# The last feed-forward stage of a four-layer transformer block as one program, with its second bias added to the residual rows by GpSimd

## The chip, the cores and the metric

The kernel runs on one core of a Trainium2 chip. The metric is the device time of one execution in microseconds (us), as the median of several runs; lower is better. All data are float32 unless a name says otherwise.

## What is computed

The reference applies four layers to x of shape (4, 512, 256). Each adds a gated attention and a gated feed-forward part to the residual x. The change touches only the last step, the feed-forward part of layer 3:

```
def _L3_ffn_ref(x, W1, b1, W2, b2):
    def _ternary(w):
        scale = jnp.maximum(jnp.mean(jnp.abs(w)), 1e-08)
        w_t = jnp.clip(jnp.round(w / scale), -1.0, 1.0)
        return w + jax.lax.stop_gradient(w_t - w)
    h = jnp.einsum('bsd,fd->bsf', x, _ternary(W1)) + b1
    h = jax.nn.gelu(h, approximate=False)
    return jnp.einsum('bsf,df->bsd', h, _ternary(W2)) + b2

x = x + jnp.tanh(g_ffn[3]) * _L3_ffn_ref(_layernorm(x), W1, b1, W2, b2)
```

x has 2048 rows of 256, W1 is 1024 x 256, W2 is 256 x 1024. Both weights are rounded to -1, 0 or 1 after a division by their mean absolute value.

## The kernel before

The residual stays in the on-chip memory as the tile `resid` (`c.X`): 128 partitions x 16 row tiles x 256, four tiles to a batch. `build` runs eight stages one after the other. A stage is made of blocks: a block holds one program for each engine, and all engines meet at its end before the next block begins. After each stage `end_stage` (L79) has a block of its own in which GpSimd clears the stage's semaphores one by one (L83). After the last stage `store` (L3254) sends all 16 tiles of `resid` to memory as one transfer of 2 MB and waits for it.

The stage in question, `layer3_ffn`, ran in these blocks:

- `start_loads` (L434): SyncE's queue issues the loads of W1 and b1, ScalarE's those of W2 and b2 (L439).
- `normalise` (L115): VectorE takes row statistics of 16 tiles (L121, L124, L126), ScalarE the square root (L161), VectorE the reciprocal (L129) and the normalised rows `XN` (L145). TensorE transposes them (L180) and ScalarE copies them to `XNT` (L167).
- `finish_loads` (L445): SyncE waits until the loads are there.
- The rounding (L2354): VectorE sums the absolute values of W1 and of W2 (L2360). TensorE adds the sums of the partitions (L2375). Then VectorE works out both scales (L2362, L2363) and makes four passes over each weight (L2366, L2367, L2368, L2370), W1 first.
- The products (L2379): TensorE's order is written out by hand as up(0), up(1), down(0), up(2), down(1), up(3), down(2), down(3). `up(n)` (L2388) has 8 column groups of batch n, each of two 512-column products; ScalarE turns each group into `hid` with Gelu (L2417). `down(n)` (L2399) has 4 row tiles, each of eight 256-column products and a ninth (L2401) that adds b2: a product of a row of ones with b2, over a single partition. VectorE adds each tile, times tanh of the gate, to its rows of the residual (`add_scaled`, L187).

A float32 product stands in the trace as two matrix instructions and two weight loads.

Of the kernel before, what the change touches and what calls it, by code (L numbers as in the profile page):

```python
# [22 lines left out]
P = 128  # L23
# [2312 lines left out]
def layer3_ffn(c, w):  # L2336
    nc = c.nc
    nf = FF3 // P
    with ExitStack() as ctx:
        sb = lambda n, shape, dt=F32: c.sb(ctx, "f3_" + n, shape, dt)  # L2340
        W1, W2 = sb("W1", [P, DK * FF3]), sb("W2", [P, nf * D])
        b1, b2 = sb("b1", [P, nf]), sb("b2", [1, D])
        hid = sb("hid", [P, 2, nf, S])
        c.XNT = sb("XNT", [P, DK, T])
        weights = start_loads(c, "f3", [(W1[:, :], w["W1_T"].rearrange("p k n -> p (k n)")),
                           (W2[:, :], w["W2_T"].rearrange("p k n -> p (k n)")),
                           (b1[:, :], w["b1_cols"]), (b2[:, :], w["b2"].rearrange("(a n) -> a n", a=1))])
        layernorm(c, ctx, "f3_ln", placed=True)
        finish_loads(c, weights)
        with ExitStack() as early:  # L2350
            rounded = c.sb(early, "f3_rounded", [P, 2, DK * FF3])
            tot, scale = c.sb(early, "f3_tot", [P, 2]), c.sb(early, "f3_scale", [P, 2])
            v, summed = Tally(c.sem("f3_w_dve")), c.sem("f3_summed")
            with nc.Block() as block:  # L2354
                @block.vector
                def _(dve):
                    def then(ins):
                        dve.wait_ge(v.sem, v.mark(ins))
                    for i, Wt in enumerate((W1, W2)):
                        then(dve.tensor_reduce(tot[:, i:i + 1], Wt[:, :], X_AXIS, ALU.add, apply_absolute_value=True))  # L2360
                    dve.wait_ge(summed, 1)
                    then(dve.tensor_scalar(scale[:, :], c.PS[:, 0, 0:2], 1.0 / (D * FF3), 1e-8, ALU.mult, ALU.max))  # L2362
                    then(dve.reciprocal(scale[:, :], scale[:, :]))  # L2363
                    for i, Wt in enumerate((W1, W2)):
                        R = rounded[:, i, :]
                        then(dve.tensor_scalar(R, Wt[:, :], scale[:, i:i + 1], MAGIC, ALU.mult, ALU.add))  # L2366
                        then(dve.tensor_scalar(R, R, -MAGIC, 1.0, ALU.add, ALU.min))  # L2367
                        then(dve.scalar_tensor_tensor(out=R, in0=R, scalar=-1.0, in1=Wt[:, :], op0=ALU.max,  # L2368
                                                      op1=ALU.subtract))
                        then(dve.tensor_tensor(Wt[:, :], Wt[:, :], R, ALU.add))  # L2370

                @block.tensor
                def _(pe):
                    pe.wait_ge(v.sem, 2)
                    pe.matmul(c.PS[:, 0, 0:2], c.ones[:, :], tot[:, :], start=True, stop=True).then_inc(summed, 1)  # L2375
        s = {k: c.sem("f3_" + k) for k in ("made", "gelu", "out", "added")}
        W1v = W1[:, :].rearrange("p (k n) -> p k n", k=DK)
        W2v = W2[:, :].rearrange("p (k n) -> p k n", k=nf)
        with nc.Block() as block:  # L2379
            @block.tensor  # L2380
            def _(pe):
                def up(n):
                    for f in range(nf):
                        i = n * nf + f
                        if i >= 4:
                            pe.wait_ge(s["gelu"], i - 3)
                        for k in range(DK):
                            mm = pe.matmul(c.PS[:, i % 4, :], W1v[:, k, f * P:(f + 1) * P],  # L2388
                                           c.XNT[:, k, n * S:(n + 1) * S], start=(k == 0), stop=(k == DK - 1))
# [19 lines left out]
            @block.scalar  # L2409
            def _(act):  # L2410
                for n in range(B):
                    for f in range(nf):
                        i = n * nf + f
                        act.wait_ge(s["made"], i + 1)
                        if n >= 2 and f == 0:
                            act.wait_ge(s["out"], QT_B * (n - 1))
                        act.activation(hid[:, n % 2, f, :], c.PS[:, i % 4, :], ACT.Gelu, bias=b1[:, f:f + 1])\  # L2417
                           .then_inc(s["gelu"], 1)

            @block.vector  # L2420
            def _(dve):
                for i in range(NT):
# [987 lines left out]
```

## Time and profile before

| What | Value |
|---|---|
| median of 3 runs | 2190.39 us (2186.9 to 2190.84) |
| the profiled execution's own time | 2207.02 us |
| span of the profile, first to last instruction | 2205.2 us |
| instructions | 28753 |
| busy: TensorE, VectorE, ScalarE, GpSimd | 82%, 41%, 22%, 14% of the span |
| mean granted TensorE clock | 0.856 of full speed |

The span is what the instructions of the profiled execution cover; its own time is 1.8 us more, and it is 0.8% above the median of the runs without a profile. The shares are means over eight stages. The last stage takes only the stretch from about 2032 us to the end, some 8% of the span, and is to be read from its own rows.

### The profile page before, as it was taken

To read this page: it belongs to the slowest core of one execution; us is meant where nothing else is said; L and a number is where in the kernel's file an instruction comes from. 1 tells how busy PE (TensorE), PEld (TensorE's weight loads), DVE (VectorE), ACT (ScalarE), POOL (GpSimd) and SP (SyncE) were. 2 spreads that over 40 slices of the span, in tenths; PEclk is the share of its full clock that TensorE was granted. 3 is DMA by queue.
4 is the path that set the end of the run, shared out by engine and by line. 5 is a ranking of instruction groups with operands and counts; after the bars stand their busy time and mean duration, and the time that the engine had idled before them with its cause. 6 is when DMAs were issued, how large, how long until landed. Compare 5 with 4: busy or idle time off the path is not lost. (4 is left out here: it accounts for less than half of the span.)

```text
span 2205.2 us, 28753 instructions
## 1 busy us (share of the span) xinstructions
PE 1797.7 (82%) x9697; PEld 1087.2 (49%) x9698; DVE 903.7 (41%) x3616; ACT 492.6 (22%) x993; POOL 309.6 (14%) x254
## 2 busy tenths in 40 slices
PE   7888698994687875988699999735998499997598
PEld 4355554552233754555344444533665155664365
DVE  4999131222411134253536665371232413663400
ACT  2111431110211011242324444200110122331210
POOL 2775420002001000000201110001000410000000
PEclk7899799997767777899659999757999695999799
DMA  8200530111200000000401000352332300001001
GB/s 228 70 1 1 174 131 10 43 38 57 95 1 0 0 35 1 0 1 1 133 1 44 21 20 1 136 186 103 117 117 86 105 0 1 2 2 39 0 0 38
DMA packets 72318, 112.53 MB, mean 51 GB/s; under 512 B 7685, under 2 KB 52708, under 8 KB 70212
## 3 DMA queue, kind: packets, MB, share of 16 engines
q1 hardware_dynamic: 64382, 91.42, 12.8%
q0 software_dynamic: 4096, 11.54, 1.7%
q10 hardware_dynamic: 3718, 8.00, 1.1%
q8 instruction: 70, 1.15, 0.2%
q14 instruction: 52, 0.43, 0.1%
HBM read 92.44 MB, written 18.50 MB: 50 GB/s over the span
## 5 line engine op out<-in xcount | busy, mean ns | idle before, releaser
L1912 DVE CUSTOM_DVE_ANT_0 a_junk<-PS,a_masks 128x128 f32<-128x128 f32 (+3 forms) x256 | 115.6, 488 | 110.5 <-PE PS L1788 108.2
L187 DVE SCALAR_TENSOR_TENSOR resid<-PS,tanh_gates,resid 128x256 f32<-128x256 f32 x96 | 46.2, 483 | 271.3 <-PE PS L2401 119.6
L1987 ACT ACTIVATE a_PT<-PS,a_pen_cols 128x512 f32<-128x512 f32 (+3 forms) x256 | 120.8, 523 | 154.3 <-PE PS L1805 154.3
L1788 PE MATMUL PS<-a_KS,a_QS 32*128 32x512 f32 (+3 forms) x512 | 141.2, 543 | 13.6 <-DVE a_neg_max L1912 11.6
L1802 PE MATMUL PS<-a_QS,a_KS 32*128 32x128 f32 (+3 forms) x512 | 115.0, 527 | 0.0
L615 DVE CUSTOM_DVE_ANT_0 a_products<-PS,a_near 128x128 f32<-128x128 f32 x512 | 110.5, 285 | 7.2 <-PE PS L794 7.0
L1788 PEld LDWEIGHTS PS<-a_KS,a_QS 32*128 32x128 f32 x512 | 60.1, 206 | 75.9 <-DVE a_neg_max L1912 50.1
L2229 DVE CUSTOM_DVE_ANT_0 a_junk<-PS,a_masks 128x144 f32<-128x144 f32 x256 | 68.3, 304 | 68.2 <-PE PS L2135 67.8
L2757 POOL DMA_INDIRECT f_c_got<-expert_out,f_place x32 | 31.3, 979 | 416.1 <-PEq L2753 407.0
L2135 PE MATMUL PS<-a_KS,a_QS 32*128 32x144 f32 x512 | 86.4, 375 | 3.6 <-DVE a_neg_max L2229 2.8
L2658 PE MATMUL PS<-f_W,f_e_hidT 128*128 x368 | 83.3, 379 | 0.9 <-DVE f_e_hidT L2723 0.9
L2288 ACT ACTIVATE a_PT<-PS 128x288 f32<-128x288 f32 (+1 forms) x128 | 51.4, 402 | 107.9 <-PE PS L2154 107.9
L2150 PE MATMUL PS<-a_QS,a_KS 32*128 32x144 f32 (+1 forms) x512 | 73.3, 366 | 0.0
L2135 PEld LDWEIGHTS PS<-a_KS,a_QS 32*128 32x128 f32 x512 | 55.3, 210 | 36.5 <-DVE a_neg_max L2229 21.3
L2658 PEld LDWEIGHTS PS<-f_W,f_e_hidT 128*128 128x128 f32 x368 | 68.2, 190 | 9.9 <-issue 1.6
L2388 PE MATMUL PS<-f_XNT,f_W 128*128 128x512 f32 x128 | 58.7, 619 | 15.5 <-PEq L2354 15.5
L794 PE MATMUL PS<-a_QW,a_qcT 96*128 96x512 f32 x128 | 64.3, 643 | 6.9 <-DVE a_scores L615 6.2
L871 POOL TENSOR_TENSOR a_terms<-a_near,a_probs 128x2048 f32<-128x2048 f32 x16 | 58.1, 3632 | 51.6 <-DVE a_probs L635 51.6
L2077 PE MATMUL PS<-a_ctxT,a_Wk 128*128 128x512 f32 x64 | 29.2, 619 | 41.4 <-DMA a_ctxT<-in_ctx_T_dram 41.4
L739 PE MATMUL PS<-a_WVO,a_attT 128*128 128x256 f32 x256 | 59.4, 386 | 0.0
L2399 PE MATMUL PS<-f_W,f_hid 128*128 128x256 f32 x256 | 59.2, 384 | 0.0
L2711 DVE TENSOR_TENSOR f_e_hid<-PS,f_e_act_h 128x512 f32<-128x512 f32 x23 | 15.9, 691 | 104.0 <-ACT f_e_act_h L2685 104.0
(467 smaller groups left out, 3584.8 us busy)
## 6 DMA issues: line engine op xcount, KB each, us to landing
f_e_brow<-in_L_ffn_b_dram SPq DMA_DIRECT2D x23, 512.0 KB, 4.0
f_W<-in_L_ffn_W_dram SPq DMA_DIRECT2D x8, 1024.0 KB, 11.9
f_e_xr<-expert_in SPq DMA_DIRECT2D x46, 128.0 KB, 2.1
expert_out<-f_e_y SPq DMA_DIRECT2D x46, 128.0 KB, 1.7
f_Wg<-in_L_ffn_gate_w_dram SPq DMA_DIRECT2D x2, 2048.0 KB, 15.0
f_Wu<-in_L_ffn_up_w_dram SPq DMA_DIRECT2D x2, 2048.0 KB, 20.3
f_Wd<-in_L_ffn_down_w_dram SPq DMA_DIRECT2D x4, 1024.0 KB, 13.7
a_KS<-in_ctx_key_slots_dram SPq DMA_DIRECT2D x4, 1024.0 KB, 7.1
```

The source lines that it names most:

```text
L615: last = dve.tensor_tensor_reduce(unused[:, n % 2, FAR * h + j - 1, :], PS[:, g, h * P:(h + 1) * P], near[:, t, j, :], 1.0, 0.0, ALU.mult, ...
L739: mm = pe.matmul(bank, attT[:, t % 2, m, :], WVO[:, m, :], start=False, stop=(m == H // 2 - 1))
L794: pe.matmul(PS[:, g, :], qcT[:, t * P:(t + 1) * P], QW[:, 4 * g:4 * g + 4, :], start=True, stop=True).then_inc(s["q_made"], 1)
L1788: pe.matmul(PS[:, i % RING_A, 0:n], QS[r, g, b * S + qt * P:b * S + (qt + 1) * P], KS[r, b % 2, g, 0:n], start=True, stop=True).then_inc(s ...
L1802: pe.matmul(PS[:, BANK_B + j, 0:width(kt)], KS[r, b % 2, g, kt * P:(kt + 1) * P], QS[r, g, b * S + kt * P:(b + 1) * S], start=True, stop=F ...
L1912: dve.tensor_tensor_reduce(junk[:, i % 4, 0:n], PS[:, i % RING_A, 0:n], masks[:, b % 2, qt, 0:n], -1.0, 3e38, ALU.add, ALU.min, neg_max[:, ...
L1987: act.activation(PT[:, u % PT_RING, j, 0:width(kt)], PS[:, BANK_B + j, 0:width(kt)], ACT.Exp, bias=bias).then_inc(s["exped"], 1)
L2135: pe.matmul(PS[:, i % RING_A, 0:SPAN], QS[r, g, b * S + qt * P:b * S + (qt + 1) * P], KS[r, g, b, qt * P:qt * P + SPAN], start=True, stop= ...
L2150: pe.matmul(PS[:, BANK_B + j, 0:n], KS[r, g, b, WINDOW + kt * P:WINDOW + (kt + 1) * P], QS[r, g, b * S + kt * P:b * S + kt * P + n], start ...
L2229: dve.tensor_tensor_reduce(junk[:, i % 4, :], PS[:, i % RING_A, 0:SPAN], masks[:, min(qt, 1), :], -1.0, 3e38, ALU.add, ALU.min, neg_max[:, ...
L2399: pe.matmul(c.PS[:, 4 + i % 4, 0:D], hid[:, n % 2, f, t * P:(t + 1) * P], W2v[:, f, :], start=(f == 0), stop=False)
L2658: mm = pe.matmul(c.PS[:, 7, 0:D], hidT[:, t.par, f, :], weights_out[:, f, bass.ds(e, 1), :].rearrange("p a n -> p (a n)"), start=(f == 0), ...
```

## The change

The whole last stage becomes one block, and `store` is gone; its transfers are in the stage's own SyncE program. What differs for each engine:

- SyncE issues all four loads, W1 and b1 on one semaphore, W2 and b2 on another. b2 is now read into all 128 partitions. Later SyncE sends the finished rows out: each of the first three batches as one transfer (512 KB), the last one tile by tile (128 KB each), as VectorE reports them added.
- VectorE sums W1 between the variances and the reciprocal of their roots, then normalises, then rounds W1 alone, then sums W2 and rounds it, then adds the results to the rows.
- TensorE adds the partitions' sums of W1 ahead of the transposes and those of W2 between up(0) and up(1). It starts up(0) when W1 is rounded and down(0) when W2 is. The ninth product of each row tile is gone.
- GpSimd multiplies b2 by tanh of the gate and adds the result to the residual rows, a batch to an instruction, once W1 is rounded (so after the statistics and the normalisation have read the rows). VectorE's additions to a batch wait for it.

The core of the diff (`then` has VectorE wait for the instruction just issued; `sb` and the views of the weights are as before):

```diff
-def layer3_ffn(c, w):
+def layer3_ffn(c, w, out):
...
-        layernorm(c, ctx, "f3_ln", placed=True)
-        finish_loads(c, weights)
...
+        out_rows = out.rearrange("b (t p) d -> p (b t) d", p=P)
+        sent = [(QT_B * n, QT_B * (n + 1)) for n in range(B - 1)] + [(t, t + 1) for t in range(NT - QT_B, NT)]
+
         with nc.Block() as block:
+            @block.sync
+            def _(sp):
+                sp.dma_start(W1[:, :], w["W1_T"].rearrange("p k n -> p (k n)")).then_inc(s["w1_in"], 16)
+                sp.dma_start(b1[:, :], w["b1_cols"]).then_inc(s["w1_in"], 16)
+                sp.dma_start(W2[:, :], w["W2_T"].rearrange("p k n -> p (k n)")).then_inc(s["w2_in"], 16)
+                sp.dma_start(b2[:, :], w["b2"].partition_broadcast(P)).then_inc(s["w2_in"], 16)
+                for first, last in sent:
+                    sp.wait_ge(s["added"], last)
+                    sp.dma_start(out_rows[:, first:last, :], c.X[:, first:last, :]).then_inc(s["stored"], 16)
+                sp.wait_ge(s["stored"], 16 * len(sent))
+
+            @block.vector
+            def _(dve):
...
+                def ternary(i, Wt):
+                    R, one = rounded[:, i, :], scale[:, i:i + 1]
+                    dve.wait_ge(s["summed"], i + 1)
+                    then(dve.tensor_scalar(one, PS[:, BANK_SUM, 2 * i:2 * i + 1], 1.0 / (D * FF3), 1e-8, ALU.mult, ALU.max))
+                    then(dve.reciprocal(one, one))
+                    then(dve.tensor_scalar(R, Wt[:, :], one, MAGIC, ALU.mult, ALU.add))
+                    then(dve.tensor_scalar(R, R, -MAGIC, 1.0, ALU.add, ALU.min))
+                    then(dve.scalar_tensor_tensor(out=R, in0=R, scalar=-1.0, in1=Wt[:, :], op0=ALU.max, op1=ALU.subtract))
+                    at["weights", i] = steps.mark(dve.tensor_tensor(Wt[:, :], Wt[:, :], R, ALU.add))
...
+                dve.wait_ge(s["w1_in"], 32)
+                total(0, W1)
+                dve.wait_ge(s["root"], 1)
+                then(dve.reciprocal(rstd[:, :], std[:, :]))
+                for t in range(NT):
+                    ready[t] = steps.mark(dve.tensor_scalar(XN[:, t, :], c.X[:, t, :], mv[:, t, 0:1], rstd[:, t:t + 1],
+                                                            ALU.subtract, ALU.mult))
+                ternary(0, W1)
+                dve.wait_ge(s["w2_in"], 32)
+                total(1, W2)
+                ternary(1, W2)
+                for i in range(NT):
+                    dve.wait_ge(s["out"], i + 1)
+                    dve.wait_ge(s["lifted"], i // QT_B + 1)
+                    add_scaled(dve, c, 7, c.X[:, i, :], PS[:, 4 + i % 4, 0:D]).then_inc(s["added"], 1)
...
             @block.tensor
             def _(pe):
+                def column_sum(i):
+                    pe.wait_ge(steps.sem, at["sum", i])
+                    pe.matmul(PS[:, BANK_SUM, 2 * i:2 * i + 1], c.ones[:, :], tot[:, i:i + 1], start=True, stop=True)\
+                      .then_inc(s["summed"], 1)
...
                         for f in range(nf):
-                            pe.matmul(c.PS[:, 4 + i % 4, 0:D], hid[:, n % 2, f, t * P:(t + 1) * P], W2v[:, f, :],
-                                      start=(f == 0), stop=False)
-                        pe.matmul(c.PS[:, 4 + i % 4, 0:D], c.ones[0:1, :], b2[:, :], start=False, stop=True)\
-                            .then_inc(s["out"], 1)
+                            mm = pe.matmul(PS[:, 4 + i % 4, 0:D], hid[:, n % 2, f, t * P:(t + 1) * P], W2v[:, f, :],
+                                           start=(f == 0), stop=(f == nf - 1))
+                        mm.then_inc(s["out"], 1)
...
+                pe.wait_ge(steps.sem, at["weights", 0])
                 up(0)
-                for n in range(B):
+                column_sum(1)
+                up(1)
+                pe.wait_ge(steps.sem, at["weights", 1])
+                down(0)
+                for n in range(1, B):
                     if n + 1 < B:
                         up(n + 1)
                     down(n)
...
+            @block.gpsimd
+            def _(pool):
+                pool.wait_ge(s["w2_in"], 32)
+                pool.tensor_scalar(gated_b2[:, :], b2[:, :], c.tg[:, 7:8], None, ALU.mult).then_inc(s["gated"], 1)
+                pool.wait_ge(s["gated"], 1)
+                pool.wait_ge(steps.sem, at["weights", 0])
+                for b in range(B):
+                    x = c.X[:, b * QT_B:(b + 1) * QT_B, :]
+                    pool.tensor_tensor(x, x, gated_b2[:, :].unsqueeze(1).to_broadcast([P, QT_B, D]), ALU.add)\
+                        .then_inc(s["lifted"], 1)
...
         for st in stages:
             st()
             c.end_stage()
-        store(c, out)
```

How it moves instructions, at three places. First VectorE between the statistics and the additions. Before (L121 to L145 normalise, L2360 to L2370 round; a row of UNCONDITIONAL_BRANCH is the end or the start of a block):

```order
L129 RECIPROCAL f_ln_rstd<-f_ln_std 128x16
L145 TENSOR_SCALAR f_ln_XN<-resid,f_ln_mv,f_ln_rstd 128x256 x16
L115 UNCONDITIONAL_BRANCH
L2355 UNCONDITIONAL_BRANCH
L2360 TENSOR_REDUCE f_tot<-f_W 128x1 x2
L2362 TENSOR_SCALAR f_scale<-PS 128x2
L2363 RECIPROCAL f_scale<-f_scale 128x2
L2366 TENSOR_SCALAR f_rounded<-f_W,f_scale 128x2048
L2367 TENSOR_SCALAR f_rounded<-f_rounded 128x2048
L2368 SCALAR_TENSOR_TENSOR f_rounded<-f_rounded,f_W 128x2048
L2370 TENSOR_TENSOR f_W<-f_W,f_rounded 128x2048
L2366 TENSOR_SCALAR f_rounded<-f_W,f_scale 128x2048
```

Now (L2376 is the sum, L2382 to L2387 the rounding):

```order
L2395 TENSOR_SCALAR f_std<-f_mv 128x16
L2376 TENSOR_REDUCE f_tot<-f_W 128x1
L2399 RECIPROCAL f_rstd<-f_std 128x16
L2401 TENSOR_SCALAR f_XN<-resid,f_mv,f_rstd 128x256 x16
L2382 TENSOR_SCALAR f_scale<-PS 128x1
L2383 RECIPROCAL f_scale<-f_scale 128x1
L2384 TENSOR_SCALAR f_rounded<-f_W,f_scale 128x2048
L2385 TENSOR_SCALAR f_rounded<-f_rounded 128x2048
L2386 SCALAR_TENSOR_TENSOR f_rounded<-f_rounded,f_W 128x2048
L2387 TENSOR_TENSOR f_W<-f_W,f_rounded 128x2048
L2376 TENSOR_REDUCE f_tot<-f_W 128x1
```

One weight's sum stands ahead of the reciprocal, the other's behind the rounding of W1; the block ends in between are gone.

Second TensorE, from the transposes to the first row tiles. Before (L2375 the sum, L2388 up, L2399 down, L2401 the product with b2):

```order
L115 UNCONDITIONAL_BRANCH
L2372 UNCONDITIONAL_BRANCH
L2375 MATMUL PS<-f_tot,ones 128x2
L2354 UNCONDITIONAL_BRANCH
L2380 UNCONDITIONAL_BRANCH
L2388 MATMUL PS<-f_XNT,f_W 128x512 x32
L2399 MATMUL PS<-f_W,f_hid 128x256 x8
L2401 MATMUL PS<-f_b,ones 128x256
L2399 MATMUL PS<-f_W,f_hid 128x256 x8
L2401 MATMUL PS<-f_b,ones 128x256
L2399 MATMUL PS<-f_W,f_hid 128x256 x8
```

Now (L2434 the sum, L2466 the transposes, L2443 up, L2454 down):

```order
L2430 UNCONDITIONAL_BRANCH
L2434 MATMUL PS<-f_tot,ones 128x1
L2466 MATMUL PS<-ident,f_XN 128x128 x32
L2443 MATMUL PS<-f_XNT,f_W 128x512 x16
L2434 MATMUL PS<-f_tot,ones 128x1
L2443 MATMUL PS<-f_XNT,f_W 128x512 x16
L2454 MATMUL PS<-f_W,f_hid 128x256 x32
L2443 MATMUL PS<-f_XNT,f_W 128x512 x16
L2454 MATMUL PS<-f_W,f_hid 128x256 x32
L2443 MATMUL PS<-f_XNT,f_W 128x512 x16
L2454 MATMUL PS<-f_W,f_hid 128x256 x64
```

The sum is two instructions, one ahead of the transposes and one behind the 16 products of up(0), and no product with b2 interrupts a row tile.

Third GpSimd at the end of the program, where L83 clears semaphores. Before (two stage ends, the last one of the attention stage and the one of this stage):

```order
L80 UNCONDITIONAL_BRANCH
L83 ISA x28
L79 UNCONDITIONAL_BRANCH
L80 UNCONDITIONAL_BRANCH
L83 ISA x11
L79 UNCONDITIONAL_BRANCH
```

Now:

```order
L80 UNCONDITIONAL_BRANCH
L83 ISA x28
L79 UNCONDITIONAL_BRANCH
L2481 UNCONDITIONAL_BRANCH
L2484 TENSOR_SCALAR f_gated_b<-f_b,tanh_gates 128x256
L2489 TENSOR_TENSOR resid<-resid,f_gated_b 128x1024 x4
L2358 UNCONDITIONAL_BRANCH
L80 UNCONDITIONAL_BRANCH
L83 ISA x14
L79 UNCONDITIONAL_BRANCH
```

The stage has five instructions on GpSimd and 14 semaphores to clear where it had 11, and the clearing is the last thing in the program instead of standing ahead of the store.

## Rows read from the trace of the kernel before

**Rows 1.** The page's chain that ended last: share of the span by line
```profile
PE PS L2388 3%; PE PS L2399 3%; PE PS L2401 0%; DVE resid L187 0%
```

**Rows 2.** The same chain in order of time: start us, us, what
```profile
2069.16 30.66 PE PS L2388 x64
2099.81 3.45 PE PS L2399 x16
2103.26 0.62 PE PS L2401 x2
2103.89 3.65 PE PS L2399 x16
...
2116.71 13.93 PE PS L2388 x32
2130.64 3.45 PE PS L2399 x16
...
2195.52 0.48 DVE resid L187
```

**Rows 3.** The timeline from the stage's start: start us, us, instructions [idle before, releaser]
```profile
2028.89 0.48 DVE L187 SCALAR_TENSOR_TENSOR resid<-PS,tanh_gates,resid 128x256 f32<-128x256 f32 x1 [2.16 <-PE PS L2195]
2031.89 0.33 SPq L439 DMA_DIRECT2D f_W<-in_L_ffn_W_T_dram  x1
...
2033.36 5.32 DVE L121 BATCH_NORM_STATS2 f_ln_stats<-resid 128x6 f32<-128x256 f32 x16 [3.99 <-PEq L434]
...
2039.79 0.17 DVE L126 TENSOR_SCALAR f_ln_std<-f_ln_mv 128x16 f32<-128x16 f32 x1
...
2040.53 5.26 DVE L145 TENSOR_SCALAR f_ln_XN<-resid,f_ln_mv,f_ln_rstd 128x256 f32<-128x256 f32 x16
```

**Rows 4.** The same, the rounding up to the first product
```profile
2048.43 4.61 DVE L2360 TENSOR_REDUCE f_tot<-f_W 128x1 f32<-128x2048 f32 x2 [2.64 <-PEq L445]
...
2053.79 0.16 DVE L2362 TENSOR_SCALAR f_scale<-PS 128x2 f32<-128x2 f32 x1 [0.76 <-PE PS L2375]
...
2061.42 1.29 DVE L2366 TENSOR_SCALAR f_rounded<-f_W,f_scale 128x2048 f32<-128x2048 f32 x1
...
2066.33 2.29 DVE L2370 TENSOR_TENSOR f_W<-f_W,f_rounded 128x2048 f32<-128x2048 f32 x1
```

**Rows 5.** The store in the timeline, and SyncE's wait: us, times, longest
```profile
2197.30 0.40 SPq L3257 DMA_DIRECT2D out_dram<-resid  x1
...
SPq L3254 <- DMA out_dram<-resid: 7.1, 1, 7.1
```

**Rows 6.** DMA issues: out<-in, queue, count, KB each, us to landing
```profile
f_W<-in_L_ffn_W_T_dram SPq DMA_DIRECT2D x1, 1024.0 KB, 7.1
...
a_Wk<-in_L_xattn_Wk_slots_dram SPq DMA_DIRECT2D x1, 512.0 KB, 3.2
```

**Rows 7.** The same: stores of 128 KB in an earlier stage
```profile
expert_out<-f_e_y SPq DMA_DIRECT2D x22, 128.0 KB, 1.7
```

**Rows 8.** GpSimd's groups in the attention stage before: engine busy us, mean ns | idle before
```profile
L2322 POOL TENSOR_TENSOR resid<-resid,a_gated_bo 128x1024 f32<-128x1024 f32 x4 | 9.3, 2352 | 0.1
...
L2318 POOL TENSOR_SCALAR a_gated_bo<-a_bo,tanh_gates 128x256 f32<-128x256 f32 x1 | 1.0, 958 | 32.1 <-SPq L2104 32.1
```

**Rows 9.** Windows: stretch, length, PE, PEld, DVE, ACT, POOL busy, PEclk, DMA share, GB/s
```profile
1120.00:1160.00 40.00, 39.35 (x208) 14.42 (x206) 16.93 (x65) 14.48 (x30) 0.00 (x0) 0.54 0.00 1
2069.00:2072.00 3.00, 2.84 (x4) 1.32 (x5) 0.00 (x0) 1.28 (x1) 0.00 (x0) 0.50 0.00 0
2072.00:2075.00 3.00, 3.00 (x5) 1.20 (x4) 0.00 (x0) 0.69 (x1) 0.00 (x0) 0.50 0.00 0
2075.00:2077.00 2.00, 2.00 (x6) 0.86 (x5) 0.00 (x0) 0.69 (x1) 0.00 (x0) 0.98 0.00 0
2099.00:2195.00 96.00, 96.00 (x353) 64.15 (x352) 7.26 (x15) 11.68 (x17) 0.00 (x0) 1.00 0.00 0
...
2044.00:2045.00 1.00, 1.00 (x9) 1.00 (x8) 1.00 (x4) 0.79 (x2) 0.00 (x0) 0.81 0.00 0
```

More of the change, by code:

```diff
@@ L2333 @@
 FF3 = 1024
-def layer3_ffn(c, w):
-    nc = c.nc
+def layer3_ffn(c, w, out):
+    nc, PS = c.nc, c.PS
     nf = FF3 // P
+    BANK_SUM = 7
     with ExitStack() as ctx:
@@ L2349, in layer3_ffn @@
-        finish_loads(c, weights)
[L2350 to L2375, printed above, removed]
@@ L2376, in layer3_ffn @@
-        s = {k: c.sem("f3_" + k) for k in ("made", "gelu", "out", "added")}
+        b1, b2, gated_b2 = sb("b1", [P, nf]), sb("b2", [P, D]), sb("gated_b2", [P, D])
+        hid, XNT, XN = sb("hid", [P, 2, nf, S]), sb("XNT", [P, DK, T]), sb("XN", [P, NT, D])
+        rounded, tot, scale = sb("rounded", [P, 2, DK * FF3]), sb("tot", [P, 2]), sb("scale", [P, 2])
+        stats, mv, std, rstd = sb("stats", [P, NT, 6]), sb("mv", [P, NT, 2]), sb("std", [P, NT]), sb("rstd", [P, NT])
+        s = {k: c.sem("f3_" + k) for k in ("w1_in", "w2_in", "root", "summed", "turned", "xnt_out", "made", "gelu", "out",
+                                           "added", "gated", "lifted", "stored")}
@@ L2387, in up @@
                         for k in range(DK):
-                            mm = pe.matmul(c.PS[:, i % 4, :], W1v[:, k, f * P:(f + 1) * P],
-                                           c.XNT[:, k, n * S:(n + 1) * S], start=(k == 0), stop=(k == DK - 1))
+                            mm = pe.matmul(PS[:, i % 4, :], W1v[:, k, f * P:(f + 1) * P], XNT[:, k, n * S:(n + 1) * S],
+                                           start=(k == 0), stop=(k == DK - 1))
                         mm.then_inc(s["made"], 1)
@@ L2398, in down @@
                         for f in range(nf):
-                            pe.matmul(c.PS[:, 4 + i % 4, 0:D], hid[:, n % 2, f, t * P:(t + 1) * P], W2v[:, f, :],
-                                      start=(f == 0), stop=False)
-                        pe.matmul(c.PS[:, 4 + i % 4, 0:D], c.ones[0:1, :], b2[:, :], start=False, stop=True)\
-                            .then_inc(s["out"], 1)
-                up(0)
-                for n in range(B):
+                            mm = pe.matmul(PS[:, 4 + i % 4, 0:D], hid[:, n % 2, f, t * P:(t + 1) * P], W2v[:, f, :],
+                                           start=(f == 0), stop=(f == nf - 1))
+                        mm.then_inc(s["out"], 1)
+                column_sum(0)
+                for i in range(NT // 2):
+                    pe.wait_ge(steps.sem, ready[2 * i + 1])
+                    if i == 7:
+                        pe.wait_ge(s["xnt_out"], 1)
+                    bank = PS[:, i % 7, :].rearrange("p (k q) -> p k q", k=DK)
+                    for t in range(2):
+                        for k in range(DK):
+                            mm = pe.transpose(bank[:, k, t * P:(t + 1) * P], XN[:, 2 * i + t, k * P:(k + 1) * P],
+                                              c.ident[:, :])
+                    mm.then_inc(s["turned"], 1)
+                pe.wait_ge(s["xnt_out"], NT // 2)
+                pe.wait_ge(steps.sem, at["weights", 0])
+                up(0)
+                column_sum(1)
[3 more added lines that the diff above has]
+                for n in range(1, B):
                     if n + 1 < B:
@@ L2407, in _ @@
                     down(n)
[L2409 to L2422, printed above, removed]
-                    dve.wait_ge(s["out"], i + 1)
-                    add_scaled(dve, c, 7, c.X[:, i, :], c.PS[:, 4 + i % 4, 0:D]).then_inc(s["added"], 1)
+            @block.gpsimd
[8 more added lines that the diff above has]
+                        .then_inc(s["lifted"], 1)
 E = 8
@@ L3249, in layer2_ffn @@
         collect(c, "f2_c", place, ys, 6)
-def store(c, out):
-    stored = c.sem("stored")
-    with c.nc.Block() as block:
-        @block.sync
-        def _(sp):
-            sp.dma_start(out.rearrange("b (t p) d -> p (b t) d", p=P), c.X[:, :, :]).then_inc(stored, 16)
-            sp.wait_ge(stored, 16)
 def build(nc, a, out):
@@ L3278, in build @@
             lambda: layer3_attention(c, a["ctx_T"], part("L3_xattn_"), a["const_pad_counts"]),
-            lambda: layer3_ffn(c, part("L3_ffn_")),
+            lambda: layer3_ffn(c, part("L3_ffn_"), out),
         ]
```

37 lines of the change are left out of this document (31 added, 6 removed).

## The prediction

> **What bounds the kernel now.** I read the page's chain of work that ended last first, and then the same chain in order of time. The chain is nothing but TensorE's products of this stage and the last addition: L2388, L2399, L2401, L187 [rows 1]. In order of time it runs without a hole from the first product at 2069.16 us to the last addition at 2195.52 [rows 2], so in that stretch a product left out is time gained, and nothing done by VectorE or GpSimd counts unless TensorE comes to wait for it. Ahead of 2069.16 the timeline of the stage decides [rows 3, 4]: TensorE has only the transposes to do there, and what ends last is VectorE, one pass after the other, with holes where all engines meet between blocks. Behind 2196.00 (2195.52 and 0.48) the store alone counts: it is issued at 2197.30, SyncE waits 7.1 us for it [rows 5], and the span ends at 2205.2. So there are three parts, each with its own bound: VectorE and block ends, TensorE, and one 2 MB transfer. The profiled execution's own time is 2207.0 us, 1.8 us outside the span; the sum is made against it. The median of the runs without a profile is 0.8% lower, 2190.4; I take the same difference off it (0.8% of the terms below is 0.3 us).
>
> **Up to the first product.** What leaves the path of VectorE:
> - The start. The statistics began at 2033.36, because they stood behind the block in which SyncE and ScalarE issue the loads, whose first issue is at 2031.89 [rows 3]. In one block they start with it: 1.5 us less.
> - Two block ends between the last normalised row (2040.53 and 5.26, so 2045.79) and the first sum (2048.43) [rows 3, 4]: 2.6 us, now nothing.
> - The sum of W2, half of the 4.61 us for two [rows 4]: 2.3 us. The sum of W1 stays on the path, earlier. It now runs while ScalarE takes the root, which left a hole ahead of the reciprocal (2039.96 to 2040.53, of which some 0.25 is the reciprocal) [rows 3]: 0.3 us.
> - The trip to TensorE for the partitions' sums, from the end of the sums at 2053.04 to 2053.79 [rows 4]: 0.75 us. For W1 it now passes beside the 5.26 us of normalising.
> - The rounding of W2, 2061.42 to 2068.62 (2066.33 and 2.29) [rows 4]: 7.2 us, now beside up(1).
> - The block end between 2068.62 and 2069.16 [rows 2, 4]: 0.54 us, of which a plain wait leaves 0.1.
>
> Together 1.5 + 2.6 + 2.3 + 0.3 + 0.75 + 7.2 + 0.45 = 15.1; with 0.1 for new waits between instructions **15.0 us**. In the old time scale the first product starts at about 2054.2.
>
> Is W1 there in time? The sum wants it at 2031.9 + 6.6 = 2038.5 (6.6 us is from the first statistics at 2033.36 to the end of the variances at 2039.96). Before, W1 and W2 went out together from two queues, and W1 took 7.1 us [rows 6], which would be 2039.0. Now W1 has the queue's front, and 512 KB at a queue's front took 3.2 us [rows 6]. I take no wait; the bound is 0.5 us, or some 1.5 if the small b1 behind W1, which the same semaphore waits for, lands only with the rest.
>
> **TensorE's stretch.** A product with b2 shows as 0.62 us of the chain, 16 times: 9.9 us. But a row tile behind one takes 3.65 us and one behind L2388 takes 3.45 [rows 2], so 0.2 more goes at each change between a product over 128 partitions and one over a single partition: 15 times 0.2 is 3.0 us. I take both, 12.9 us, since the 3.45 is measured on the same eight products; the ends are 9.9 (the 0.2 belongs to any change of row tile) and 13.7 (a first change costs as much, 0.86 a tile). Added are two small instructions between up(0) and up(1), bounded by nothing and by the whole trip of 0.75: I take 0.4. **12.5 us** less in all, so the last tile ends at about 2054.2 + 126.3 - 12.5 = 2168.0.
>
> What is hidden there, and by what. The partitions' sums of W2 stand behind up(0) in TensorE's queue, and VectorE waits for them. up(0) takes 30.66 - 13.93 = 16.7 us [rows 2], so this rounding runs from 2071.4 to about 2079.0, while up(1) lasts to 2085.2. There are 6 us to spare; without that cover it costs up to 7.2. Everything behind it on VectorE, the additions, is wanted only from 2088.7 on. Gelu is 8 x 0.69 us in 13.9 us, as before.
>
> GpSimd's twins are in the attention stage before: one multiplication of 958 ns and four additions of 2352 ns [rows 8]. The additions run from 2054.2 to 2063.6; the first is wanted at 2088.7. Nothing on the path, with 25 us to spare. They run beside VectorE's sum of W2 and end before its rounding starts at 2071.4; the multiplication, at about 2040 when b2 has landed, falls beside the sum of W1, and if late beside the normalising passes. No row shows such passes beside GpSimd's work, so I bound it: nothing, or all of its 0.96 us. I take nothing, since the expected places do not meet. The Trainium skill (SBUF — State Buffer, section "Who interferes with whom") says that GpSimd shares a pair of ports with VectorE, held for a whole instruction, against VectorE's fast single-input passes and those with two inputs from that memory, but not against a sum. By it the additions are harmless where they stand, and the multiplication, if it meets a normalising pass, costs up to 0.96 us, which makes the sum 32.0 in place of 33.0; that is one of the rivals.
>
> **The clock.** The first 6 us of L2388 ran at a granted clock of 0.50, which is the 1.2 GHz level, behind 15 us almost without work; at 2075 it went to 0.98 and stayed at 1.00, 2.4 GHz, for the 96 us of dense products [rows 9]. Now the idle time ahead of up(0) is about 7 us. The transposes came to the upper level sooner, in the window at 2044 [rows 9], some 3 us after they began. I take the slow start as it was; if it is as short as theirs, 1.5 us come back, if there is none, 3.
>
> **The end.** From 2196.00 to 2205.2 are 9.2 us. Now only 128 KB are left to send behind the last addition, and such a store lands 1.7 us after its issue [rows 7]. The six transfers before it go beside products. What moves behind the landing is the end of the stage: the 1.3 us from 2196.00 to 2197.30, with 11 semaphores cleared. The attention stage's end took 2.5 us (2029.37 to 2031.89) [rows 3] for 28, so one is 0.07 us, and 14 make 1.5. Left are 0.1 for the wait, 1.7, 1.5 and the 0.4 that stood behind the landing (2205.2 less 2197.30, 0.4 and 7.1): 3.7 us. **5.5 us** less; 5 to 6.
>
> **The sum.** 15.0 + 12.5 + 5.5 = 33.0 us less: the profiled execution's own time 2174.0, the median 2157.4.
>
> **The rivals.**
> - Smaller gains of the same sign: the 0.2 stays at each change of tile (+3.0), b1 late (+1.5), GpSimd in the way of a normalising pass (+1.0). For it: none of these is priced by a row of its own. Against: L2388's products run without such a hole. All three give 2162.9.
> - The rounding of W2 is not hidden, so that the change does not do what it says: TensorE stands at down(0) until it is done. That needs VectorE's passes 6 us late. For it: the queue order puts them behind up(0). Against: the sum above. At most +7.2, 2164.6.
> - A shorter slow start of TensorE: 2154.4 to 2155.9. For it: the transposes' rise.
> - Slower than before: the clock stays at the lower level. Place: from up(0) to the last tile, now that work comes after a shorter rest and with fewer breaks. Price: every us of work done at 1.2 GHz in place of 2.4 costs one more. For it: between 1120 and 1160 us TensorE is busy for 39.35 of 40 us at 0.54 [rows 9]. Against: these same products ran 96 us in a row at 1.00. It decides once 33 us worth of products run at the lower level, and for the whole 110 us it gives 2267.
>
> **How the numbers follow.** The forecast has 0.68, the smaller gains 0.15, the rounding exposed 0.04, the shorter start 0.09, the clock 0.02; 0.02 is left for other causes around no change. About 0.2%, 4.4 us, is what a measurement of this kernel can tell from no change (its runs lie 3.9 us apart). The first four cases are faster: 0.96. The rest is 0.02 within 0.2% and 0.02 slower. The likeliest is 2157.4. The range goes down to 2149 (no slow start, 13.7 for the products, 6 for the end, and the runs' spread), up to 2167 (the exposed rounding, or all smaller gains, with the same spread).
>
> **What the profile would show.** Right: the statistics begin with the first load; up(0) starts some 22.3 us behind the first load issue (37.3 before) and follows the rounding of W1 at once; row tiles of about 3.45 us in a chain without holes from there to the last addition (113.8 us where it was 126.3); GpSimd's additions ended long before the first addition by VectorE; about 3.7 us from the last addition to the end. Wrong: a wait of TensorE for W2's rounding at down(0), a wait of VectorE for a load ahead of the first sum, row tiles of 3.65, longer passes beside GpSimd, a granted clock of 0.50 beyond the first 6 us, or a tail over 5 us.

## The result, and the profile after the change

The changed kernel takes 2155.48 us (median of 4 runs, 2145.43 to 2159.88) against 2188.64 us for the kernel before (4 runs, 2179.6 to 2190.84): a ratio of 0.985, 95% interval 0.9805 to 0.9895. That is 33.2 us less, and the interval allows 23 to 43. The profiled execution took 2159.88 us, its span is 2158.0.

Totals are too coarse for the terms of a sum, because the same code ahead of the last stage takes a different time in each execution (below). So I compare the stage by itself: from its first load issue to the last instruction of the span. Before that is 2205.2 - 2031.89 = 173.3 us [rows 3]; now it is 2158.0 - 2019.80 = 138.2 us, **35.1 us less**. It falls in three parts: the lead (first load issue to the first product of up(0)), the products (to the start of the last addition), and the tail (from the end of the last addition).

| | before | forecast | after |
|---|---|---|---|
| lead | 37.3 | 22.3 | 22.0 |
| products | 126.4 | 113.8 | 112.35 |
| tail | 9.2 | 3.7 | 3.35 |
| stage | 173.3 | 140.3 | 138.2 |

The chain that ended last, in order of time (start us, us, what), of the changed kernel:

```profile
2019.85 5.33 DVE f_stats L2390 x16
...
2026.45 2.19 DVE f_tot L2376
...
2028.84 5.33 DVE f_XN L2401 x16
...
2039.38 2.30 DVE f_W L2387
2041.68 0.14 issue
2041.82 15.64 PE PS L2443 x32
2057.46 0.12 PE PS L2434 x2
2057.57 13.84 PE PS L2443 x32
2071.41 13.81 PE PS L2454 x64
...
2126.51 27.64 PE PS L2454 x128
2154.15 0.02 issue
2154.17 0.48 DVE resid L187
```

Up to 2041.68 it is VectorE, pass after pass without the holes of [rows 3, 4]; from 2041.82 it is TensorE, and four row tiles take 13.81 us, 3.45 each, where they took 3.65 and 0.62 [rows 2]. The sum between up(0) and up(1) takes 0.12 us.

The timeline of the same kernel shows what stands beside the chain (start us, us, instructions, idle before):

```profile
2019.80 0.33 SPq L2361 DMA_DIRECT2D f_W<-in_L_ffn_W_T_dram  x1
...
2028.26 0.93 POOL L2484 TENSOR_SCALAR f_gated_b<-f_b,tanh_gates 128x256 f32<-128x256 f32 x1 [24.93 <-DMA f_b<-in_L_ffn_b_dram]
...
2041.59 2.28 DVE L2376 TENSOR_REDUCE f_tot<-f_W 128x1 f32<-128x2048 f32 x1
...
2041.82 9.29 POOL L2489 TENSOR_TENSOR resid<-resid,f_gated_b 128x1024 f32<-128x1024 f32 x4 [12.64 <-DVE f_W L2387]
...
2062.91 2.29 DVE L2387 TENSOR_TENSOR f_W<-f_W,f_rounded 128x2048 f32<-128x2048 f32 x1
2074.91 0.48 DVE L187 SCALAR_TENSOR_TENSOR resid<-PS,tanh_gates,resid 128x256 f32<-128x256 f32 x1 [9.70 <-PE PS L2454]
```

The statistics start with the first load (2019.85). GpSimd's additions end at 2051.11, 23.8 us before VectorE's first addition. They run beside VectorE's sum of W2, which keeps its 2.28 us ([rows 4]: 4.61 for two). W2 is rounded at 2065.20, 6.2 us before up(1) ends. GpSimd's multiplication ran from 2028.26 to 2029.19, 0.35 us of it beside the first normalising passes (from 2028.84), where I had it beside the sum of W1 alone; the 16 passes took 5.33 us in place of 5.26. In the runs below without GpSimd's multiplication they take 5.26 again.

TensorE's granted clock in the first products, by windows (columns as in [rows 9]):

```profile
2044.00:2045.00 1.00, 1.00 (x2) 0.34 (x1) 0.00 (x0) 0.00 (x0) 1.00 (x2) 0.50 0.00 0
2045.00:2046.00 1.00, 1.00 (x3) 0.38 (x2) 0.00 (x0) 0.47 (x1) 1.00 (x1) 0.91 0.00 0
...
2060.00:2150.00 90.00, 90.00 (x329) 62.26 (x328) 11.90 (x17) 15.94 (x24) 0.00 (x0) 1.00 0.06 21
```

The rise from the 1.2 to the 2.4 GHz level comes 3.4 us after the first product where it came after 5.9 [rows 9], and the dense stretch stays at 1.00. Last, SyncE's waits (us in total, times, longest): only 1.4 us are left for the landing of the last piece, where it was 7.1 for the whole [rows 5].

```profile
SPq L2367 <- DVE resid L187: 130.6, 7, 64.0
SPq L2358 <- DMA out_dram<-resid: 1.4, 1, 1.4
```

### The profile page after: what moved, and what is told of

It is laid out like the page before. It is cut to its first block and busy times, and to the rows that moved or that the text cites. A ratio compares the mean times of both kernels' runs of the same rounds, so it can differ in the third digit from the quotient of the medians.

```text
span 2158.0 us, 28670 instructions
## 1 busy us (share of the span) xinstructions
PE 1771.7 (82%) x9667; PEld 1078.4 (50%) x9668; DVE 904.4 (42%) x3618; ACT 492.6 (23%) x993; POOL 319.7 (15%) x259
## 5 line engine op out<-in xcount | busy, mean ns | idle before, releaser
L1788 PE MATMUL PS<-a_KS,a_QS 32*128 32x512 f32 (+3 forms) x512 | 137.1, 522 | 14.0 <-DVE a_neg_max L1912 11.6
L1788 PEld LDWEIGHTS PS<-a_KS,a_QS 32*128 32x128 f32 x512 | 58.7, 200 | 73.2 <-DVE a_neg_max L1912 50.9
L2135 PE MATMUL PS<-a_KS,a_QS 32*128 32x144 f32 x512 | 87.5, 380 | 3.5 <-DVE a_neg_max L2229 2.6
L2135 PEld LDWEIGHTS PS<-a_KS,a_QS 32*128 32x128 f32 x512 | 55.8, 214 | 37.0 <-DVE a_neg_max L2229 21.6
L2443 PE MATMUL PS<-f_XNT,f_W 128*128 128x512 f32 x128 | 57.4, 607 | 5.9 <-DVE f_W L2387 5.9
L2778 DVE TENSOR_TENSOR f_e_hid<-PS,f_e_brow 128x512 f32<-128x512 f32 x23 | 15.9, 691 | 96.2 <-PE PS L2698 96.2
## 6 DMA issues: line engine op xcount, KB each, us to landing
f_Wd<-in_L_ffn_down_w_dram SPq DMA_DIRECT2D x4, 1024.0 KB, 13.7
```

Source lines behind the costliest of these rows:

```text
L1788: pe.matmul(PS[:, i % RING_A, 0:n], QS[r, g, b * S + qt * P:b * S + (qt + 1) * P], KS[r, b % 2, g, 0:n], start=True, stop=True).then_inc(s ...
L2135: pe.matmul(PS[:, i % RING_A, 0:SPAN], QS[r, g, b * S + qt * P:b * S + (qt + 1) * P], KS[r, g, b, qt * P:qt * P + SPAN], start=True, stop= ...
L2443: mm = pe.matmul(PS[:, i % 4, :], W1v[:, k, f * P:(f + 1) * P], XNT[:, k, n * S:(n + 1) * S], start=(k == 0), stop=(k == DK - 1))
```

## The experiments

All are judged by the stage's time and its three parts. "To down" is from the first product to the first one of `down(0)`; it holds all of the slow start of TensorE's clock. Each row is one profile. The other parts repeat closely: from the first product of `down(0)` to the last addition eight of the profiles have 82.92 us and three, with the product over one partition, 95.87; the lead of 22.0 repeats within 0.2 us. "To down" does not repeat: it scatters by 1.5 us (the last row, with more work there, left out).

| kernel | stage | lead | products | to down | tail |
|---|---|---|---|---|---|
| before | 173.3 | 37.3 | 126.4 | 30.5 | 9.2 |
| changed | 138.2 | 22.0 | 112.35 | 29.4 | 3.35 |
| b2 product back | 151.85 | 21.9 | 126.0 | 30.15 | 3.4 |
| b2 product over 128 partitions | 145.6 | 21.9 | 119.8 | 29.95 | 3.4 |
| one store | 144.9 | 22.0 | 112.8 | 29.9 | 9.6 |
| W2 rounded first | 154.8 | 37.7 | 113.2 | 30.3 | 3.4 |
| the same, GpSimd behind it | 148.4 | 32.4 | 112.1 | 29.15 | 3.4 |
| GpSimd beside W1's rounding | 146.4 | 30.1 | 112.4 | 29.5 | 3.35 |
| GpSimd 14 additions later | 139.2 | 22.1 | 113.1 | 30.1 | 3.5 |
| GpSimd 34 additions later | 175.6 | 22.1 | 149.2 | 30.1 | 3.8 |
| before, b2 by GpSimd | 159.35 | 37.6 | 111.9 | 29.0 | 9.4 |
| product and store back | 157.3 | 21.9 | 125.3 | 29.5 | 9.6 |
| W1 in halves | 135.1 | 18.8 | 112.4 | 29.5 | 3.4 |
| halves and more | 134.4 | 14.0 | 116.45 | 33.5 | 3.5 |

**The product with b2 put back into the changed kernel.**

```diff
-                                           start=(f == 0), stop=(f == nf - 1))
+                                           start=(f == 0), stop=False)
+                        mm = pe.matmul(PS[:, 4 + i % 4, 0:D], c.ones[0:1, :], b2[0:1, :], start=False, stop=True)
```

> The changed kernel with the ninth product of a row tile (one partition of ones by b2) back, and GpSimd's work gone. Compared by the stage's time, from the first load issue to the last instruction: 173.3 us before, 138.2 changed. My theory, that the product costs 0.62 us and the change between 128 partitions and one costs 0.2 more each tile: row tiles of 4.27 us, stage +12.9, so 151.1. The rival, that only the product itself counts: +9.9, 148.1. If the lower share came from GpSimd's part: below +9.

The products take 13.7 us more; 0.7 of it lies ahead of the first row tile (to down 30.15 against 29.4), a later rise of the clock (4.8 us after the first product against 3.4). 12.95 are left, my theory's 12.9. The row tiles are those of [rows 2] again.

**The same product over all 128 partitions.** GpSimd fills a tile with zeros and copies b2 into one row; the product is ones by that tile.

```diff
+                        mm = pe.matmul(PS[:, 4 + i % 4, 0:D], c.ones[:, :], gated_b2[:, :], start=False, stop=True)
...
+                pool.memset(gated_b2[:, :], 0.0).then_inc(s["lifted"], 1)
...
+                pool.tensor_copy(gated_b2[0:1, :], b2[0:1, :]).then_inc(s["gated"], 1)
```

> The same ninth product, but over all 128 partitions (ones by a tile with b2 in one row and zeros elsewhere). If the change of the number of partitions is what costs above the product, a row tile takes 3.45 + 0.43 = 3.88 us and the stage 138.2 + 6.9 = 145.1. If any ninth product costs as much, 4.27 us and 151.1 as with one partition.

Its chain in order of time (L2453 the eight products of a row tile, L2455 the ninth):

```profile
2054.60 3.45 PE PS L2453 x16
2058.05 0.43 PE PS L2455 x2
2058.48 3.45 PE PS L2453 x16
2061.94 0.43 PE PS L2455 x2
```

The ninth product takes 0.43 us in place of 0.62, and the tile behind it 3.45 in place of 3.65. From the first row tile on 6.9 us are added, 16 times 0.43. So of the 12.95 us, 6.9 are the product and 6.1 are the two changes between 128 partitions and one, about 0.2 us each. That a change costs this is shown; why is not.

**One transfer of 2 MB at the end.**

```diff
-        sent = [(QT_B * n, QT_B * (n + 1)) for n in range(B - 1)] + [(t, t + 1) for t in range(NT - QT_B, NT)]
+        sent = [(0, NT)]
```

> The changed kernel, but with one transfer of 2 MB behind the last addition in place of seven. My theory: the pieces gave 5.9 us, all behind the last addition: tail 9.2 us, stage 144.1, products unchanged at 112.3 us. Rival: part of the gain was the order of the block ends, then the tail is well below 9.2 with one transfer too; or the early transfers slowed the products, then those are shorter than 112.3.

The tail is 9.6 us, 6.2 more. That is 0.35 above the kernel before. Three more semaphores are cleared, 0.2 us by the 0.07 each of the prediction; where the rest comes from was not followed. The products took 0.5 us more, all of it ahead of the first row tile (to down 29.9 against 29.4), so the clock again (a rise after 4.3 us) and not the transfers: with the pieces and without them the stretch from `down(0)` to the last addition takes 82.92 us.

**Both weights rounded before the first product.**

```diff
-                pe.wait_ge(steps.sem, at["weights", 0])
-                up(0)
                 column_sum(1)
-                up(1)
                 pe.wait_ge(steps.sem, at["weights", 1])
+                up(0)
+                up(1)
```

> The changed kernel, but with both weights rounded before the first product, as before the change. My theory: the sum of W2 (2.3), the trip to TensorE (0.75) and its rounding (7.2, with its scale 0.35) come back onto the path: up(0) starts 10.4 us later, stage 148.6. Rival: some of it was hidden by something else already, for instance less than 7.5 us more. The slow start of the clock should stay near 3 us of loss; if the longer rest lengthens it, up to 1.5 us more.

This missed. The lead grew by 15.7 us, not 10.4, and ended above that of the kernel before. VectorE's passes over W2 in that run:

```profile
2036.33 2.55 DVE L2384 TENSOR_SCALAR f_rounded<-f_W,f_scale 128x2048 f32<-128x2048 f32 x1
2038.91 3.25 DVE L2385 TENSOR_SCALAR f_rounded<-f_rounded 128x2048 f32<-128x2048 f32 x1
2042.19 4.31 DVE L2386 SCALAR_TENSOR_TENSOR f_rounded<-f_rounded,f_W 128x2048 f32<-128x2048 f32 x1
2046.54 2.29 DVE L2387 TENSOR_TENSOR f_W<-f_W,f_rounded 128x2048 f32<-128x2048 f32 x1
```

The first three are 1.3, 2.0 and 2.0 us longer than in the changed kernel; the fourth, behind GpSimd's last addition, is not. The next two runs ask whether it is GpSimd.

**GpSimd's additions beside the rounding of W1.**

```diff
-                pool.wait_ge(steps.sem, at["weights", 0])
+                pool.wait_ge(steps.sem, ready[NT - 1])
```

> GpSimd's four additions start when the last row is normalised, beside the rounding of W1, not behind it. Forecast's theory (they stand behind the rounding for a reason): they share a memory port with VectorE's fast and two-input passes, so either the four passes over W1 wait, 7.2 us becoming up to 16 and the stage up to 9 us longer, or GpSimd's additions stretch beyond 2.36 us and VectorE's stay. Rival: they don't meet, both keep their durations and the stage stays at 138.2.

The stage is 8.2 us longer, all of it in the lead. The timeline of VectorE and of GpSimd:

```profile
2034.56 3.29 DVE L2384 TENSOR_SCALAR f_rounded<-f_W,f_scale 128x2048 f32<-128x2048 f32 x1
2037.88 3.25 DVE L2385 TENSOR_SCALAR f_rounded<-f_rounded 128x2048 f32<-128x2048 f32 x1
2041.16 4.31 DVE L2386 SCALAR_TENSOR_TENSOR f_rounded<-f_rounded,f_W 128x2048 f32<-128x2048 f32 x1
2045.51 4.31 DVE L2387 TENSOR_TENSOR f_W<-f_W,f_rounded 128x2048 f32<-128x2048 f32 x1
...
2034.42 13.25 POOL L2489 TENSOR_TENSOR resid<-resid,f_gated_b 128x1024 f32<-128x1024 f32 x4 [5.14 <-DVE f_scale L2382]
```

Each pass over the 2048 columns is 2.0 us longer, whether it has one input of this memory (1.29, 1.23 alone) or two (2.29 alone), and GpSimd's four take 13.25 us in place of 9.29: 2.35, 3.32, 3.32 and 4.38. Neither side is spared, and they take turns: the additions end at 2036.77, 2040.05, 2043.32 and 2047.67, the passes 1.1 us behind each of the first two and 2.1 us behind each of the last two. The Trainium skill (SBUF — State Buffer, section "Who interferes with whom") says that the ports that the two share are an exclusive lock, that beside a fast pass the one that comes second blocks for a whole instruction, that a pass with two inputs from this memory meets GpSimd's reads too, and that a sum does not meet GpSimd. The traces agree: 2.0 us more on each pass here, 2.28 us for the sum beside GpSimd in the changed kernel.

**Both weights first, and GpSimd behind them.** The edit of "Both weights rounded before the first product", with `at["weights", 1]` in GpSimd's wait besides.

> As the run with both weights rounded first, but GpSimd's additions wait for the rounding of W2 too, so they meet no pass over a weight. There the passes over W2 took 2.6, 3.3, 4.3 and 2.3 us in place of 1.3, 1.2, 2.3 and 2.3. If that is GpSimd's doing, they return to 7.2 us in sum, up(0) starts 32.4 us after the first load issue (22.0 changed, 37.7 there) and the stage takes 148.7. If the passes are long for another reason, it stays near 154.8.

The passes over W2 are back at their own length:

```profile
2046.39 1.23 DVE L2385 TENSOR_SCALAR f_rounded<-f_rounded 128x2048 f32<-128x2048 f32 x1
2047.65 2.29 DVE L2386 SCALAR_TENSOR_TENSOR f_rounded<-f_rounded,f_W 128x2048 f32<-128x2048 f32 x1
```

The lead is 32.4 us and the stage 148.4: with GpSimd out of the way the rounding of W2 with its sum and trip costs 10.4 us, and the 5.3 us more in the run before were GpSimd's.

**GpSimd later.** N further additions into an unused tile ahead of the four, N = 14 and N = 34:

```diff
+                for i in range(N):
+                    if i:
+                        pool.wait_ge(s["waste"], i)
+                    pool.tensor_tensor(waste[:, :, :], c.X[:, 0:QT_B, :],
+                                       gated_b2[:, :].unsqueeze(1).to_broadcast([P, QT_B, 256]), ALU.add)\
+                        .then_inc(s["waste"], 1)
+                pool.wait_ge(s["waste"], N)
```

> 14 more additions of the same kind into an unused tile ahead of GpSimd's four (33 us). They end 44 us after up(0) starts, where the first addition of VectorE is wanted 33 us after it. My theory: VectorE's first additions come 1 to 4 us late, TensorE does not wait since it has four banks in hand (it needs the first one 57 us after up(0) starts), stage 138.2. Rival: the stretch of 9.4 us is close to the path, stage up to 3 us longer.

> 34 more additions (80 us). The first batch is ready 82.6 us after up(0) starts, TensorE wants its bank at 57: it stands 25 to 26 us, stage 164. This shows from what length GpSimd's work would decide. Rival: less than 15 us, since later parts of the products catch up (they can't in my theory, the queue is in order).

With 14 the stage is 1.0 us longer, but not where either theory had it. Its chain at `down(0)`:

```profile
2063.25 1.90 DVE f_rounded L2385
2065.15 0.02 issue
2065.18 3.28 DVE f_rounded L2386
2068.46 0.02 issue
2068.48 4.34 DVE f_rounded L2387
2072.82 0.02 issue
2072.84 4.34 DVE f_W L2388
2077.18 0.04 issue
2077.22 2.86 PE PS L2455 x12
```

The additions now lie beside the rounding of W2; the first of its passes stretches by 0.6 us and the other three by the same 2 us each, the 6 us to spare are used up, and TensorE stands 0.5 us for W2. VectorE's first addition came at 2089.22, 8.5 us behind its row tile (2077.22 and 3.45), and TensorE did not wait for that. The other 0.5 us are spread over the lead, the first tiles and the tail. With 34 the stage is 37.4 us longer, not 26. TensorE stood 33.2 us:

```profile
2065.09 13.90 PE L2444 MATMUL PS<-f_XNT,f_W 128*128 128x512 f32 x32
2112.22 7.99 PE L2455 MATMUL PS<-f_W,f_hid 128*128 128x256 f32 x24 [33.24 <-DVE resid L187]
```

I had left out three things: the waits between the further additions (0.08 us each), the 6 us that they lost to the rounding of W2 on the way, and the clock behind such a rest. It was granted at 0.50 from 2112.22 to 2117, and the four row tiles there took 16.6 us in place of 13.8. The point from which GpSimd decides is as argued: the first row tile that needs a bank back.

**One part of the change alone, in the kernel before:** b2 by GpSimd, added in the block of the products.

```diff
-                        pe.matmul(c.PS[:, 4 + i % 4, 0:D], c.ones[0:1, :], b2[:, :], start=False, stop=True)\
-                            .then_inc(s["out"], 1)
+                        mm.then_inc(s["out"], 1)
...
+                for b in range(B):
+                    x = c.X[:, b * QT_B:(b + 1) * QT_B, :]
+                    pool.tensor_tensor(x, x, gated_b2[:, :].unsqueeze(1).to_broadcast([P, QT_B, D]), ALU.add)\
+                        .then_inc(s["lifted"], 1)
```

> The kernel before with one part of the change alone: b2 added by GpSimd in the block of the products. My theory: row tiles of 3.45 us, products 126.3 - 12.9 = 113.4, stage 173.3 - 12.9 = 160.4. Rival: in this order the additions stand nearer to the first use and eat part of it, less than 10 us gained.

The products fall by 14.4 us, of which 1.5 lie ahead of the first row tile (to down 29.0 against 30.5). The rest is 12.95 us, as from the other side. With the old rest of TensorE ahead of it (the order of the rounding is unchanged here) the clock rose 3.0 us after the first product, earlier than in the other runs that start with it low, and 2.9 us earlier than in the kernel before.

**The product and the single store both back** (the two edits above together), so that only the one block and its order are left of the change.

> The changed kernel with the product with b2 (one partition) and the single store back, and no work on GpSimd: what is left of the change is the one block and the order in it. If the parts add, the stage takes 138.2 + 12.95 + 6.2 = 157.4, with up(0) 22.0 us after the first load issue; a clock that rises up to 1 us later adds that. If they share something, 1 us or more less.

157.3 us: the parts add. The one block with its order is worth 16.0 us to the kernel before (1.0 of it the earlier rise of the clock, to down 29.5 against 30.5), the single store costs 6.2 and the product 12.95 on top of the changed kernel.

**Attempts to beat the change.** First, W1 rounded in halves of its columns, `up(0)` starting with the first:

```diff
+                    for h in range(2):
+                        cut = slice(h * FF3 // 2, (h + 1) * FF3 // 2)
+                        R, Wh = R3[:, :, cut], W1v[:, :, cut]
...
+                        at["half", h] = steps.mark(dve.tensor_tensor(Wh, Wh, R, ALU.add))
...
+                        if i in (0, nf // 2):
+                            pe.wait_ge(steps.sem, at["half", i // (nf // 2)])
```

> An attempt to beat the changed kernel: W1 is rounded in two halves of its columns, and up(0) starts when the first half is done. My theory: up(0) starts 3.5 us earlier (18.5 us after the first load issue), the second half comes while TensorE has work for 7 us, stage 134.7. Rival: the slow start of the clock takes it back in part (up to 1.5 us), or GpSimd's additions now meet the rounding of W2: then passes of 3.3 and 4.3 us there and a wait at down(0).

The stage is 3.1 us shorter. The lead gave 3.2, a little less than 3.5, since eight passes over 1024 columns cost more than four over 2048 (0.75 against half of 1.29, for one). Second, besides the halves, ScalarE sums W1, GpSimd's additions wait for the last normalised row, only the first batch's rows are normalised ahead, and the other transposes stand between the groups of `up(0)`:

```diff
+                act.activation(rounded[:, 0, :], W1[:, :], ACT.Abs, accum_out=tot[:, 0:1]).then_inc(s["abs"], 1)
...
+                rows(range(QT_B))
                 halves()
+                rows(range(QT_B, NT))
...
+                        if n == 0 and f >= 2:
+                            turn_rows(f)
```

> The halves, and besides: ScalarE sums W1, only the first batch's rows are normalised ahead of the rounding, and the transposes of the other rows stand between the groups of up(0). My theory: VectorE's path to the first half is 6.9 (root) + 1.3 (four tiles) + 1.2 (wait for the sum) + 0.35 + 3.7, so up(0) starts some 13.5 to 14 us after the first load issue; the transposes put 2.6 us into up(0); stage 132 to 133, the median some 6 us under the changed kernel's. Rival: the transposes' waits for ScalarE's copies open holes in up(0), and the stage is no shorter than with the halves alone.

The stage is 3.8 us shorter than the change's, but only 0.7 shorter than with the halves alone. The timeline of `up(0)` (L2467 its products, L2491 the transposes):

```profile
2040.18 0.60 PE L2491 MATMUL PS<-ident,f_XN 128*128 128x128 f32 x4
...
2040.62 1.88 PE L2467 MATMUL PS<-f_XNT,f_W 128*128 128x512 f32 x4
...
2051.40 0.28 PE L2456 MATMUL PS<-f_tot,ones 128*128 128x1 f32 x2
...
2052.38 7.99 PE L2467 MATMUL PS<-f_XNT,f_W 128*128 128x512 f32 x18 [0.70 <-ACT f_XNT L2432]
```

The lead fell by 8.0 us as worked out, but `up(0)` and `up(1)` take 4.1 us more: 2.6 for the six pairs of transposes (0.44 each), 0.7 of waiting for ScalarE's last copy, and some 0.6 because the clock rose only 4.6 us after the first product (3.4 in the changed kernel). By the median of 6 runs it takes 2151.69 us, a ratio of 0.9821 (0.9775 to 0.9866) to the kernel before; against the changed kernel's 0.985 the intervals overlap, and the whole program does not tell the two apart. Both attempts beat the change in the stage's own time, in one profile each.

## Why the prediction held, and where it did not

- **The forecast.** 2157.4 us against 2155.48, inside the range; as a difference 33.0 us against 33.2. That the two differences lie so close is luck, since the measured one is known to within 10 us. The stage's own time tests it better: 33.0 us forecast, 35.1 measured. The terms were small on the same side, by 0.25 (lead), 1.5 (products) and 0.35 (tail).
- **Up to the first product:** 15.0 forecast, 15.3 measured. W1 and b1 were there before the sum wanted them, so the bound of 0.5 to 1.5 for a late load was not needed. Of the 15.3, the run with GpSimd behind puts 10.4 on W2's sum, trip and rounding (I had 2.3 + 0.75 + 7.2 = 10.25); the other 4.9 are the start, the block ends and the hidden root.
- **The product with b2:** 12.9 forecast, 12.95 measured from either kernel, and the choice of adding the 0.2 us at each change was confirmed by the run over 128 partitions. The lower bound of 9.9 would have been wrong.
- **The sum between up(0) and up(1):** taken at 0.4, it is 0.12.
- **The slow start of TensorE.** This is the step that missed: "I take the slow start as it was". up(0) took 15.64 us where 16.73 were taken over, 1.1 less, most of the way to the rival that had 0.09. The prediction set the old rest of 15 us against one of 7 and left the effect open; the runs tie the rise to neither: behind rests of about 15 us the clock rose after 3.0, 3.5 and 5.9 us, behind rests of 5 to 7 us after 3.3 to 4.8. In the runs of this study the time to `down(0)` lies between 29.0 and 30.5 us (leaving out the last attempt, which has more work there); the two ends are the kernel before and the kernel before with b2 by GpSimd, which have the same rest ahead. So the 1.1 us are within what one execution differs from another, and nothing ties them to the change. The prediction had this in its range (whose lower end has no slow start), but as a case of its own with 0.09 and not as a scatter of every case. Without it the stage gave 34.0 us for the 33.0 forecast.
- **The end:** 5.5 forecast, 5.85 measured. The last 128 KB landed 1.7 us after their issue, as in [rows 7]; the block ends took 0.35 less than I had from the semaphores.
- **The rivals.** The exposed rounding did not come: 6.2 us to spare, 6 forecast. The clock at the lower level did not come: 1.00 for the whole stretch. GpSimd in the way of a normalising pass came, at 0.07 us. The additions met nothing, but only because of where they stand. I had reckoned the price as up to 0.96 us for the multiplication alone; the runs show that the additions would have cost 8.2 us beside the rounding of W1 and 5.3 beside that of W2. The rule was cited for a small term where it held the largest risk of this change.
- **What a measurement tells.** I put it at 0.2% from three runs that lay 3.9 us apart. That was too small: of 11 later runs of the kernel before, on one chip, ten lie between 2172.04 and 2196.96 us, 1.1%, and one took 2205.51. The upper end of the range was also added up short: 2164.6 and the spread of 3.9 make 2168.5, not 2167. Neither mattered to the outcome.

## What to carry to other kernels

Where a program's total scatters more than the term in question, compare a stage by itself, from an instruction that opens it to one that ends it: parts of 0.1 us then add up, as they did here to 157.3 us against 157.4 foreseen. Keep the stretch in which the clock rises apart: it scattered by 1.5 us here. When work goes to GpSimd, look not only at whether it is done in time but at what VectorE does beside it: that GpSimd's additions wait for the rounding of W1, and not only for the last normalised row, which is all that the data needs, was worth 8 us. A bias through a product over one partition costs twice the product itself, for the change to and fro; if it must stay on TensorE, over 128 partitions it is half as dear.

## What the runs showed of the hardware that I had not expected

The same instructions ahead of the last stage take very different times. The stage's first load was issued at 2031.89 us in the profile of the kernel before and at 1996.65 in that of the kernel with b2 by GpSimd, whose program is the same up to there: 35 us, more than the whole change is worth. It is not a difference of chips alone: four profiles taken on one chip, with the same instructions up to there, have it at 1996.65, 1998.94, 2019.83 and 2025.01. Part of it is in sight in the products of two attention stages. Those of L1788 span 1079.3 to 1368.3 us in the one and 1065.8 to 1344.9 in the other, 289.0 against 279.1 us. The window of the second, for the one of [rows 9] with a clock of 0.54:

```profile
1120.00:1160.00 40.00, 37.57 (x308) 16.02 (x308) 25.67 (x97) 19.18 (x41) 7.57 (x6) 0.96 0.01 2
```

The products of L2135 span 195.0 us (1797.5 to 1992.5) against 183.7 (1775.1 to 1958.8); from 1840 to 1880 us the clock is 0.58 in the first and 1.00 in the second. So TensorE's granted clock rises at different moments in these stages. The two stages vary apart: in the run with one store L1788 is long (289 us) and L2135 short (183). What decides the moment was not tried, and where the rest of the 35 us goes was not followed.
